# Two graph-attention layers: the places of splits, bias, statistics and output norms in three engines' orders are changed

**Profile.** How to read it: one execution, slowest core, us unless ns; L and a number is a source line. 1 busy time by engine, 2 the same in 40 slices (tenths; PEclk the granted TensorE clock), 3 DMA queues, 4 the chain that set the end, 5 groups by cost and what they waited for, 6 DMA issues and landing times. The chain is left out here.

```text
span 1023.5 us, 36791 instructions
## 1 busy us (share of the span) xinstructions
PE 926.8 (91%) x11904; PEld 714.1 (70%) x11904; DVE 951.3 (93%) x3048; ACT 846.0 (83%) x1801; POOL 637.9 (62%) x779
## 2 busy tenths in 40 slices
PE   1799999999999999999999999998888888888884
PEld 1567777777767777777777777777677677677663
DVE  3799999999999999999999999899999999999994
ACT  3789889898898888988888888787887887887883
POOL 5456756756765665675675674556666666666754
PEclk9999999999999999999999999999999999999997
DMA  7366776666566666666666677887777777777874
GB/s 190 66 128 141 137 140 143 129 140 145 126 144 141 133 137 140 134 136 141 143 130 144 140 135 138 161 162 173 178 172 170 172 178 170 169 178 173 166 160 107
DMA packets 434230, 151.22 MB, mean 148 GB/s; under 512 B 392448, under 2 KB 421632, under 8 KB 434176
## 3 DMA queue, kind: packets, MB, share of 16 engines
q1 hardware_dynamic: 434176, 150.53, 68.9%
HBM read 24.64 MB, written 8.39 MB: 32 GB/s over the span
## 5 line engine op out<-in xcount | busy, mean ns | idle before, releaser
L785 ACT ACTIVATE prob<-score_ps,low_max 128x256 f32<-128x256 f32 x768 | 307.3, 470 | 60.3 <-DVE low_max L966 60.2
L966 DVE CUSTOM_DVE_ANT_0 score_ps<-score_ps,mask 128x256 f32<-128x256 f32 x768 | 302.0, 454 | 25.6 <-PE score_ps L1093 21.2
L1019 PE MATMUL work_ps<-hT,w_hi 128*128 128x256 f16 x1536 | 262.9, 274 | 31.3 <-DMA hT<-h_split 22.6
L1019 PE MATMUL work_ps<-hT,w_lo 128*128 128x256 f16 x768 | 210.5, 274 | 0.0
L1019 PEld LDWEIGHTS work_ps<-hT,w_hi 128*128 128x128 f16 x1536 | 139.9, 98 | 57.3 <-issue 22.7
L764 ACT ACTIVATE probT_hi<-probT_ps 128x512 f16<-128x512 f32 x192 | 114.5, 597 | 74.6 <-PE probT_ps L1108 68.8
L952 DVE TENSOR_TENSOR prob_split<-prob,prob_split 128x512 f16<-128x512 f32 x192 | 173.4, 903 | 2.9 <-ACT prob_split L773 2.9
L1019 PE MATMUL work_ps<-wo_hi,attnT 128*128 128x256 f16 x768 | 143.3, 275 | 30.8 <-DVE qk_lo L886 25.9
L1019 PE MATMUL work_ps<-w_hi,hT 128*128 128x512 f16 (+1 forms) x512 | 134.1, 326 | 16.0 <-DVE qk_lo L886 16.0
L631 POOL TENSOR_TENSOR attn_split<-attn,attn_split 128x512 f16<-128x512 f32 x96 | 112.5, 1172 | 45.2 <-ACT attn_split L755 45.2
L886 DVE SCALAR_TENSOR_TENSOR qk_lo<-work_ps,qk_hi 128x512 f16<-128x512 f32 x192 | 130.2, 678 | 5.0 <-ACT qk_hi L720 4.8
(11 more groups left out here) (64 smaller groups left out, 2526.5 us busy)
## 6 DMA issues: line engine op xcount, KB each, us to landing
x_in<-in_x SPq DMA_DIRECT2D x32, 256.0 KB, 2.9
x_res<-in_x SPq DMA_DIRECT2D x32, 256.0 KB, 2.8
mid<-y_out SPq DMA_DIRECT2D x32, 256.0 KB, 2.6
x_in<-mid SPq DMA_DIRECT2D x32, 256.0 KB, 2.4
x_res<-mid SPq DMA_DIRECT2D x32, 256.0 KB, 2.5
out<-y_out SPq DMA_DIRECT2D x32, 256.0 KB, 2.2
adj_in<-in_adj SPq DMA_DIRECT2D x64, 64.0 KB, 2.3
oddT<-prob_split SPq DMA_TRANSPOSE x192, 3.2
```

The costliest lines, as they stand in the source:

```text
L785: e = nc.scalar.activation(prob[p % 2][b][:, qt, :], score_ps[p % 2][b][:, qt * NODES:(qt + 1) * NODES], ACT.Exp, bias=low_max[:, p % 2, b ...
L966: e = nc.vector.tensor_tensor_reduce(sc, sc, mask[g.par][:, qt, :], -SCALE, BIG, ALU.add, ALU.min, low_max[:, p % 2, b, qt:qt + 1])
L1019: m = nc.tensor.matmul(dst, a, b, start=n == 0, stop=n == len(mms) - 1)
```

**Timings so far.**

| what | before |
|---|---|
| time, median of 3 | 1025.73 us |
| the profiled execution: its own time, its span | 1025.29 us, 1023.5 us |
| TensorE matmul, VectorE, ScalarE, GpSimd busy in the span | 91%, 93%, 83%, 62% |
| 700 to 1000 us (second layer): ScalarE idle before the exponentials L785, for VectorE's masking | 37.8 us |
| the same stretch: TensorE idle before the output product L1019, for VectorE's `qk_lo` | 24.2 us |
| one graph in the second layer, from one `odd_low` at 850.76 us to the same one at 861.78 us | 11.02 us |
| VectorE idle in 100 to 640 us before the masking L966, for TensorE's scores | 19.6 us |

**Reference program.**

```python
h = (x - mu) * rsqrt(var + eps) * gamma + beta      # first layer only
q, k, v = heads(h @ w_qkv.T)                        # second layer: x @ Wq, x @ Wk, x @ Wv
scores = where(mask, einsum('bihd,bjhd->bhij', q, k) * SCALE, MIN_SCORE)   # first layer: mask | eye
out = einsum('bhij,bjhd->bihd', softmax(scores), v)
x = layernorm(x + out @ w_out.T + b_out)
```

**Modification.** On GpSimd, the first layer's order becomes attention half 0, input statistics, affine, masks, output statistics, input half, attention half 1, bias. In the second layer the bias goes behind the attention half 1, which exists there only for the last graph of the first layer. On ScalarE, the first layer has both halves of the output norm and attention half 1 at the start of pair 3. In the second layer the attention half stands at the start of pair 0, the input half ahead of the exponentials of pair 0, and the output norm ahead of those of pair 1. On VectorE the input statistics stand ahead of `even_low` in the first layer, and in the second the output's mean and variance do.

```diff
--- before.py
+++ after.py
@@ -676,17 +676,16 @@
                                         wide(weights[g.layer.index].bias), ALU.add).then_inc(res_ready, 1)
 
             def iteration(it):
-
                 last, after_next = Graph(it, -1), Graph(it, 2)
                 if it.layer is LAYER0:
+                    split_attention(last, 0)
                     input_statistics(after_next)
-                    split_attention(last, 0)
                     if after_next.live and after_next.layer is LAYER0:
                         affine(after_next)
-                    finish_statistics(Graph(it, -2))
+                    masks(it)
+                    finish_statistics(finished_graph(it))
                     split_input(after_next)
                     split_attention(last, 1)
-                    masks(it)
                     add_bias(last)
                 else:
                     if last.layer is LAYER0:
@@ -696,9 +695,9 @@
                     split_input(after_next)
                     finish_statistics(finished_graph(it))
                     masks(it)
-                    add_bias(last)
                     if last.layer is LAYER0:
                         split_attention(last, 1)
+                    add_bias(last)
 
             over_graphs(pool, iteration)
 
@@ -811,32 +810,13 @@
                     e = apply_norm(x_norm, normed, x_in[g.par], t)
                 e.then_inc(x_normed, 1)
 
-            def split_attentions(it, p):
-                last, older = Graph(it, -1), Graph(it, -2)
-                if it.layer is LAYER0 and p in (0, 2):
-                    split_attention(last, p // 2)
-                if it.layer is LAYER1 and p == 0 and last.layer is LAYER0:
-                    split_attention(last, 0)
-                if it.layer is LAYER1 and p == 0 and older.layer is LAYER1:
-                    split_attention(older, 0)
-
-            def norms_and_splits(it, p):
-                if it.layer is LAYER0:
-                    if p == 0:
-                        norm_input(Graph(it, 2))
-                    if p == 1:
-                        split_input(Graph(it, 2))
-                    if p == 2:
-                        finish_output(finished_graph(it), (0,))
-                    if p == 3:
-                        finish_output(finished_graph(it), (1,))
-                else:
-                    if p == 0:
-                        split_input(Graph(it, 2))
-                    if p == 1:
-                        finish_output(finished_graph(it), (0, 1))
-                        if Graph(it, -1).layer is LAYER0:
-                            split_attention(Graph(it, -1), 1)
+            def split_attentions(it, half):
+                if Graph(it, -1).layer is LAYER0:
+                    split_attention(Graph(it, -1), half)
+                if half == 0 and Graph(it, -2).layer is LAYER1:
+                    split_attention(Graph(it, -2), 0)
+
+            def split_weights(it, p):
                 for loaded, count, stage, hi, _ in pieces_after(it, p):
                     act.wait_ge(loaded, count)
                     nc.scalar.activation(hi, stage, ACT.Copy, scale=WSCALE).then_inc(weights_hi, 1)
@@ -847,16 +827,45 @@
                         high_part(c)
 
             def iteration(it):
-                for p in range(it.layer.pairs):
-                    now, before = (Graph(it, 0), p), pairs_back(it, p, 1)
-                    high_parts(it, 2 * p - 1)
-                    split_attentions(it, p)
-                    even_high(*before)
-                    exponentials(*now, 0)
-                    exponentials(*now, 1)
-                    high_parts(it, 2 * p)
-                    odd_high(*now)
-                    norms_and_splits(it, p)
+                last = Graph(it, -1)
+                if it.layer is LAYER0:
+                    for p in range(it.layer.pairs):
+                        now, before = (Graph(it, 0), p), pairs_back(it, p, 1)
+                        split_weights(it, p)
+                        if p == 0:
+                            split_attention(last, 0)
+                        if p == 3:
+                            finish_output(finished_graph(it), (0,))
+                            finish_output(finished_graph(it), (1,))
+                        high_parts(it, 2 * p - 1)
+                        if p == 3:
+                            split_attention(last, 1)
+                        even_high(*before)
+                        exponentials(*now, 0)
+                        exponentials(*now, 1)
+                        high_parts(it, 2 * p)
+                        odd_high(*now)
+                        if p == 0:
+                            norm_input(Graph(it, 2))
+                        if p == 1:
+                            split_input(Graph(it, 2))
+                else:
+                    for p in range(it.layer.pairs):
+                        now, before = (Graph(it, 0), p), pairs_back(it, p, 1)
+                        if p == 0:
+                            split_attentions(it, 0)
+                        high_parts(it, 2 * p - 1)
+                        even_high(*before)
+                        if p == 1:
+                            finish_output(finished_graph(it), (0, 1))
+                        if p == 0:
+                            split_input(Graph(it, 2))
+                        exponentials(*now, 0)
+                        exponentials(*now, 1)
+                        high_parts(it, 2 * p)
+                        if p == 1:
+                            split_attentions(it, 1)
+                        odd_high(*now)
 
             over_graphs(act, iteration)
 
@@ -992,20 +1001,33 @@
                                         ALU.mult).then_inc(attn_done, 1)
 
             def iteration(it):
-                for p in range(it.layer.pairs):
-                    now, before, older = (Graph(it, 0), p), pairs_back(it, p, 1), pairs_back(it, p, 2)
-                    low_parts(it, 2 * p - 2)
-                    odd_low(*before)
-                    output_statistics(it, 2 * p - 2)
-                    mask_pair(*now)
-                    low_parts(it, 2 * p - 1)
-                    invert_sums(*older)
-                    even_low(*before)
-                    output_statistics(it, 2 * p - 1)
-                    normalise_pair(*older)
-                    if it.layer is LAYER0 and p == (0 if it.fixed and it.j == FIRST_J else 2):
-                        input_statistics(Graph(it, 3))
-                    split_weights(it, p)
+                if it.layer is LAYER0:
+                    for p in range(it.layer.pairs):
+                        now, before, older = (Graph(it, 0), p), pairs_back(it, p, 1), pairs_back(it, p, 2)
+                        low_parts(it, 2 * p - 2)
+                        odd_low(*before)
+                        output_statistics(it, 2 * p - 2)
+                        mask_pair(*now)
+                        low_parts(it, 2 * p - 1)
+                        if p == (0 if it.fixed and it.j == FIRST_J else 2):
+                            input_statistics(Graph(it, 3))
+                        output_statistics(it, 2 * p - 1)
+                        split_weights(it, p)
+                        invert_sums(*older)
+                        even_low(*before)
+                        normalise_pair(*older)
+                else:
+                    for p in range(it.layer.pairs):
+                        now, before, older = (Graph(it, 0), p), pairs_back(it, p, 1), pairs_back(it, p, 2)
+                        low_parts(it, 2 * p - 2)
+                        odd_low(*before)
+                        mask_pair(*now)
+                        low_parts(it, 2 * p - 1)
+                        invert_sums(*older)
+                        output_statistics(it, 2 * p - 1)
+                        even_low(*before)
+                        output_statistics(it, 2 * p - 2)
+                        normalise_pair(*older)
 
             over_graphs(dve, iteration)
```

**Estimate beforehand.** First layer bound by TensorE, second by VectorE, partly waiting; with the waits gone TensorE binds the second at 9.95 us a graph. 32 x (11.02 - 9.95) = 34 us, first layer 0, gives 992 us, range 984 to 1004.

**After the run.** Faster: a run takes 2.7% less time than it did.

| what | before | after |
|---|---|---|
| time, median of 4 runs each | 1025.61 us | 998.77 us (995.01 to 999.35) |
| ratio after to before | | 0.9734, 95% interval 0.9707 to 0.976 |
| span of the profiled execution | 1023.5 us | 997.6 us |
| first layer, one graph (GpSimd's mask to the next, mean of 24) | 19.54 us | 19.53 us |
| second layer, one graph (the same, mean of 22) | 11.02 us | 10.08 us |

A forecast was written before the change was run, and what follows sets the result against it.

The forecast's parts named there:

- both collisions: Second layer: VectorE's odd-head subtraction waits under GpSimd's bias addition (1.61 us) and input half (1.29 us), against 0.68 in the first layer.
- 1.54 us of VectorE's time: Second layer: with the waits gone, a graph loses 0.93 + 0.61 us of VectorE's 11.02, leaving 9.48.
- TensorE then binds at 9.95 us: Second layer: TensorE's 9.68 us a graph, with usual small gaps and handovers of scores, is taken as 9.95.
- 32 times the gain of a graph, 34 us: Second layer: total gain forecast as 32 x (11.02 - 9.95) = 34 us.
- the first layer would count 0: First layer: nothing cleared, TensorE has no room, extra ScalarE work about fits idle time; 0, with 4 us either way.
- the likeliest way to slower: Second layer: output norm waiting for GpSimd's statistics holds the exponentials; 1.6 us a graph lost against 1.1 won, 1042 us.

**Why the prediction was right, and where a term was off.**

The main cause of the gain is that VectorE's subtraction for the odd head, whose operands all lie in SBUF, no longer starts while a GpSimd operation on float32 inputs runs. Before, it did so twice a graph in the second layer, and took 1.61 and 1.29 us instead of 0.68. With the kernel before left in its order, and only GpSimd's input half and bias replaced by one-input uint8 operations that compute neither, the kernel took 997.25 us, against 998.77 for the change. Conversely, one more two-input float32 addition on GpSimd, laid over the subtraction in the changed kernel, took it to 1006.17 us and a graph to 10.33, while a longer one-input uint8 operation at the same place left a graph at 10.08 us.

- That both collisions would go, each subtraction falling to 0.68 us: right, the mean is 681 ns (1446 before). Of all the moves one is enough: with ScalarE's input half alone moved ahead of the exponentials the kernel took 997.55 us. GpSimd's statistics, mask and bias had stood in line behind that half, so it cleared both.
- That a graph would lose 1.54 us of VectorE's time but only 1.07 of its length, since TensorE then binds at 9.95 us: the length is close, the reason is not shown. A graph took 10.08 us, and 9.93 with the input half alone moved. TensorE's busy share rose from 88% to 95%, but VectorE's is still 97%, and TensorE's waits for VectorE's `qk_lo` did not all vanish (17.5 us in 200 before, 10.4 after). The subtractions did lose 1.53 us a graph, but VectorE's busy time went from 10.98 us a graph only to 9.74, not to the expected 9.48 (11.02 less 1.54); where the rest stays is open.
- That the sum is 32 times the gain of a graph, 34 us: this is the term that was mis-sized. Measured are 25.9 us of span, and 24.0 in the 32 graphs of the second layer, 0.75 us each on average. The steady graphs gained 0.94 us and not 1.07, the first four only 2.3 us together, and the last four lost 0.8 on balance. In one of these ScalarE's input half, now earlier in the order, waited 2.31 us for the load of its input, and the subtraction behind it lost 1.3 us; in 20 steady graphs that wait came to 0.5 us altogether. With the output norm put back the same wait was 1.51 us and the loss 0.7; with the input half alone moved, 0.26 us and no loss. That agrees with this wait as the cause of the loss, but no run tested it.
- That the first layer would count 0, with 4 us either way: right, a steady graph took 19.54 us before and 19.53 after, and the kernel after was 1.9 us ahead at the end of it. With the input half alone moved, which leaves the first layer as it was, that lead was 0.5 us; both are of single executions.
- That the likeliest way to slower was the output norm waiting for the statistics ahead of the exponentials, at 1042 us: it didn't happen, but it is real. With the output norm alone moved the kernel took 1044.03 us, ScalarE waiting 1.7 us a graph. In the changed kernel the early input half frees GpSimd in time, and that wait is gone. That the time lies near 1042 us is luck: the forecast had both collisions gone, and in this kernel the one with the input half stayed.
- The moves beside the input half brought no gain: 998.77 us with all of them and 997.55 with it alone, in overlapping intervals, and a steady graph took 0.15 us more with them. Putting the output norm back alone left 10.08 us a graph and 998.51 us. What is left to blame is VectorE's mean and variance ahead of the even head's low half, or ScalarE's attention half; this stays open.

The Trainium skill, "SBUF — State Buffer", section "Who interferes with whom", says that a VectorE instruction with two SBUF inputs contends with a GpSimd instruction that reads SBUF. Its section "SBUF: two separate sides" says that whichever of the two starts first gets the shared ports for the whole instruction. For GpSimd's operations on float32, with two inputs or one, the traces agree: the subtraction ended 0.55 us after them each time, and a GpSimd step of 0.20 us that came 0.08 us after the subtraction took 0.66. For a one-input operation on uint8 they agree only at its start: when the subtraction came 0.28 us behind one of 1.93 us it took 0.88 us, and when it came 0.69 us behind, its usual 0.68 us, though the operation ran on. The measurement decides here.

**What to carry to other kernels.**

An engine that reads as 99% busy may be standing still inside an instruction: compare the mean duration of the same instruction in two stages (0.68 and 1.45 us here) before taking its busy time as work. Look in the timeline for what GpSimd does at the start of each long one, and ask what that operation stands in line behind; the cure may be one move on a third engine. Of a set of moves, run each alone: here one carried the gain, and another was worth +1.8% alone and nothing beside the first.

**What the hardware showed beyond that.**

- The hold depends on what the GpSimd operation reads. Under one on float32 (128x512) the subtraction ended 0.54 to 0.56 us after it, whatever was left of it at the subtraction's start. The bias, the input half and the added addition have two inputs and a mask's last step has one, and all four did it.
- A one-input operation on uint8 holds it only at the start. Under one of 128x256, begun 0.02 or 0.24 us before, the subtraction took 0.92 or 0.71 us and ended 0.95 us after the operation's start. Under one of 128x512, begun 0.28 us before, it took 0.88 us and ended 1.16 us after the start; begun 0.69 us before, it took 0.68 us. Less the subtraction's own 0.68 us, that is a hold of about 0.3 and 0.5 us from the start, an estimate from these rows.
- The hold goes the other way too: the attention half on GpSimd that started 0.54 us after the subtraction did, in the kernel with the spare addition, took 1.60 us, against 1.16 with the input half alone moved, where it meets no subtraction.
